# Latent attention with a gated product: who rounds the rope weights, how key weights are centred, how attended rows are turned, and the order of the start

### Which function is being tuned?

```python
xn = layernorm(x)                                    # x: 1024 x 512
q = rms_norm(xn @ wq_a.T, q_norm_w) @ wq_b.T         # latent 192, 32 heads of 128 + 64 (rope)
q_pe = rope(q[..., 128:])
kv = xn @ wkv_a.T                                    # 64 latent + 64 rope
k_pe = rope(kv[..., 64:])
kv_up = rms_norm(kv[..., :64], kv_norm_w) @ wkv_b.T  # 32 heads of 128 key + 128 value
scores = (q_nope @ k_nope.T + q_pe @ k_pe.T) / sqrt(192)
probs = softmax(where(causal, scores, min))
s = (probs @ v).reshape(1024, 4096) @ wo.T
g = silu(xn @ dequantised(W_q, zeros, scales, scale2, mask).T + bias)
out = x + s * g
```

### Which lines change?

ScalarE's rounding of the rope weights moves to GpSimd, ahead of the two rests that GpSimd forms. The key weights arrive already as columns; TensorE multiplies them with a matrix of 1/512, which gives every column's mean on all partitions, and VectorE subtracts it. The two attended tiles of a pair lie side by side in one o_row, are turned in one transposition of 128 x 128, and are copied to o_t in two copies of 64 x 128. The latent product of the keys and the first query weights go ahead of the own rows' product; transfers and the stage orders of all engines are rearranged throughout (only their starts are shown).

```diff
-O_RING = 4
+O_RING = 2
...
-    o_row = [sb(f"o_row{i}", [P, KL]) for i in range(O_RING)]
+    o_row = [sb(f"o_row{i}", [P, 2, KL]) for i in range(O_RING)]
...
-        load_key_weights(); load_x(0); load_own(); load_x(1); load_x(2); load_x(3); load_query_weights(); load_pack(0)
-        load_own_tables(); load_pack(1); load_key_rope(0); load_pack(2); load_x(4); load_x_t(4); load_pack(3); load_x_t(5)
-        load_x_t(6); load_x(5); load_own_mask(); load_x(6); load_x_t(7); load_x(7); load_pack(4); load_key_rope(1)
-        load_pack(5); load_gate_tables(); load_pack(6); load_wv(0); load_gate_zeros(); load_gate_weights(); load_gate_mask()
-        load_pack(7); load_wv(1); load_gate_rows(); load_wo(0); load_wo(1); load_wo(2); load_wo(3); load_wo(4); load_wv(2)
-        load_wo(5); load_wv(3); load_wo(6); load_wo(7); store(0); store(1); stored()
+        load_key_weights(); load_x(0); load_x(1); load_x(2); load_x(3); load_own(); load_pack(0); load_key_rope(0)
+        load_query_weights(); load_own_tables(); load_pack(1); load_pack(2); load_x(4); load_x_t(4); load_x(5); load_pack(3)
...
-            pe.wait_ge(ot_taken, PAIRS_UNTIL[hg])
+            pe.wait_ge(ot_taken, 2 * PAIRS_UNTIL[hg])
...
         def attended_transposes(k):
 
             pe.wait_ge(o_taken, 2 * k + 2)
-            for i, u in enumerate(by_group(k)):
-                mm = pe.transpose(ps_pv[0:KL, i * P:(i + 1) * P], o_row[u % O_RING][:, :], ident[:, :])
-            mm.then_inc(ot_ready, 1)
+            pe.transpose(ps_pv[:, P:2 * P], o_row[k % O_RING][:, :, :].rearrange("p i c -> p (i c)"), ident[:, :]).then_inc(ot_ready, 1)
...
-                pe.wait_ge(ot_taken, u // 2)
+                pe.wait_ge(ot_taken, u)
...
         def warm_up(products):
 
-            pe.wait_ge(ident_ready, 2)
+            pe.wait_ge(share_ready, 1)
             for _ in range(products):
-                pe.transpose(ps_t[0][:, 0:P], ident[:, :], ident[:, :])
-
-        def keep_warm(products):
-
+                pe.matmul(ps_t[0][:, 0:P], share[:, :], share[:, :], start=True, stop=True)
+
+        def keep_warm(products, place):
+
+            dst = (ps_pv[:, 3 * P:4 * P], ps_short[:, 3 * P:4 * P], ps_t[0][:, 0:P])[place]
             for _ in range(products):
-                pe.transpose(ps_pv[:, 3 * P:4 * P], ident[:, :], ident[:, :])
+                pe.transpose(dst, ident[:, :], ident[:, :])
...
-        def key_weight_transposes():
-
-            pe.wait_ge(wkva_step, 3)
+        def key_weight_means():
+
+            pe.wait_ge(wkva_in, 16)
             for k in range(KT):
-                mm = pe.transpose(ps_y[:, k * P:(k + 1) * P], wkva[:, k * P:(k + 1) * P], ident[:, :])
-            mm.then_inc(wkva_t_ready, 1)
+                mm = pe.matmul(ps_y[:, 0:P], share[:, :], wkva[:, k, :], start=k == 0, stop=k == KT - 1)
+            mm.then_inc(wkva_mean_ready, 1)
...
-        warm_up(16); row_transposes(0); keep_warm(4); key_weight_transposes(); keep_warm(3); row_transposes(1); keep_warm(6)
-        row_transposes(2); keep_warm(3); key_product(0); row_transposes(3); own_transposes(); key_product(1); key_product(2)
-        key_product(3); own_products(); query_weights(0); query_latent_transposes(); query_weights(1); queries(0)
-        query_weights(2); queries(1); key_transposes(0); query_transposes(0); queries(2); query_weights(3); query_transposes(1)
-        key_product(4); key_product(5); scores(0); query_transposes(2); key_product(6); scores(1); queries(3); scores(2)
-        prob_transposes(0); key_product(7); prob_transposes(1); query_weights(4); scores(3); query_transposes(3)
-        prob_transposes(2); weighted_latents(0); prob_transposes(3); weighted_latents(1); scores(4); queries(4); scores(5)
-        query_weights(5); key_transposes(1); scores(6); attended_transposes(0); prob_transposes(4); query_transposes(4)
-        scores(7); weighted_latents(2); weighted_latents(3); prob_transposes(5); scores(8); queries(5); attended_transposes(1)
-        query_weights(6); scores(9); weighted_latents(4); prob_transposes(6); weighted_latents(5); query_transposes(5)
+        warm_up(8); key_weight_means(); row_transposes(0); key_product(0); row_transposes(1); row_transposes(2)
+        row_transposes(3); key_product(1); key_product(2); key_product(3); own_transposes(); query_weights(0); own_products()
+        keep_warm(6, 1); query_latent_transposes(); query_weights(1); queries(0); keep_warm(4, 0); query_weights(2); queries(1)
+        key_product(4); query_transposes(0); queries(2); key_transposes(0); query_transposes(1); query_weights(3)
+        key_product(5); scores(0); query_transposes(2); key_product(6); scores(1); queries(3); scores(2); prob_transposes(0)
...
-        def round_rope_weights(j):
-            wait_pack(act, j)
-            if j >= 2:
-                act.wait_ge(qp_ready, j - 1)
-            act.copy(b_hi[j % 2][:, :, :, KL:HW], pack_parts(j)[3]).then_inc(pe_hi, 1)
...
-            hg, (low, high) = PAIR_HEADS[k], [GROUP[u] for u in by_group(k)]
+            hg = PAIR_HEADS[k]
             if k == 0:
                 act.wait_ge(o_cleared, 2)
             if hg >= 2:
                 act.wait_ge(vp_ready, 2 * (hg - 1))
-            act.copy(o_t[hg % 2][0:KL, low:high + 1:high - low, :, :].rearrange("p t h r -> p t (h r)"),
-                     ps_pv[0:KL, 0:2 * P].rearrange("p (t c) -> p t c", t=2)).then_inc(ot_taken, 1)
+            for i in range(2):
+                act.copy(o_t[hg % 2][0:KL, GROUP[2 * k + i], :, :].rearrange("p h r -> p (h r)"),
+                         ps_pv[i * KL:(i + 1) * KL, P:2 * P]).then_inc(ot_taken, 1)
...
-            if u >= O_RING:
-                act.wait_ge(ot_ready, (u - O_RING) // 2 + 1)
-            act.activation(o_row[u % O_RING][:, :], latent_sum(u), ACT.Copy,
+            if u // 2 >= O_RING:
+                act.wait_ge(ot_ready, u // 2 - O_RING + 1)
+            act.activation(o_row[u // 2 % O_RING][:, u % 2, :], latent_sum(u), ACT.Copy,
...
-        def key_weights_taken():
-            act.wait_ge(wkva_t_ready, 1)
-            act.copy(wkva_c, ps_y[:, :].rearrange("p (k c) -> p k c", k=KT)).then_inc(wkva_ready, 1)
...
-        root_loaded(); own_deviations(); rows_taken(0); key_weights_taken(); rows_taken(1); rows_taken(2); own_taken()
-        rows_taken(3); key_squares(0); round_rope_weights(0); query_norm_squares(); key_scales(0); key_rope_columns(0)
-        query_latents_taken(); query_weights_taken(0); round_rope_weights(1); query_weights_taken(1); queries_taken(0)
...
+        root_loaded(); rows_taken(0); rows_taken(1); rows_taken(2); own_deviations(); rows_taken(3); key_rope_columns(0)
+        own_taken(); key_squares(0); key_scales(0); query_norm_squares(); query_weights_taken(0); query_latents_taken()
...
-        def key_weight_statistics():
-
+        def shares_set():
+            dve.memset(share[:, :], 1.0 / D).then_inc(share_ready, 1)
+
+        def key_weights_centred():
+
+            dve.wait_ge(wkva_mean_ready, 1)
             dve.wait_ge(wkva_in, 16)
-            dve.bn_stats(wkva_stat[:, :], wkva[:, :]).then_inc(wkva_step, 1)
-            dve.wait_ge(wkva_step, 1)
-            dve.bn_aggr(wkva_mv[:, :], wkva_stat[:, :]).then_inc(wkva_step, 1)
-
-        def key_weights_centred():
-            dve.wait_ge(wkva_step, 2)
-            dve.tensor_scalar(wkva[:, :], wkva[:, :], wkva_mv[:, 0:1], None, ALU.subtract).then_inc(wkva_step, 1)
+            dve.tensor_tensor(wkva_c, wkva, ps_y[:, 0:P].unsqueeze(1).to_broadcast([P, KT, P]), ALU.subtract).then_inc(wkva_ready, 1)
...
-        key_weight_statistics(); key_weights_centred(); own_statistics(); own_rows_normalised(); key_statistics(0)
-        key_statistics(1); key_statistics(2); key_statistics(3); key_sums(0); key_variances(0); key_norms(0); query_latents()
-        key_reciprocals(0); key_latents(0); query_latent_rests(); query_weight_rests(0); key_weights(0); query_weight_rests(1)
...
+        shares_set(); key_weights_centred(); key_statistics(0); key_statistics(1); key_statistics(2); key_statistics(3)
+        own_statistics(); key_variances(0); own_rows_normalised(); key_sums(0); key_norms(0); key_reciprocals(0)
+        key_latents(0); query_latents(); query_weight_rests(0); query_latent_rests(); key_weights(0); key_rope_scaled(0)
...
+            wait_pack(pool, j)
+            if j >= 2:
+                pool.wait_ge(qp_ready, j - 1)
+            pool.tensor_copy(hi[:, :, :, KL:HW], pack_parts(j)[3]).then_inc(pe_hi, 1)
             pool.wait_ge(pe_hi, j + 1)
             pool.tensor_tensor(lo[:, :, KL:HW], pack_parts(j)[3][:, 0], f32(hi[:, 0, :, KL:HW]), ALU.subtract).then_inc(pe_lo, 1)
...
         constants(); rope_weights(0); key_rows_turned(0); rope_weights(1); rope_weights(2); query_rows(2); rope_weights(3)
-        attended_cleared(); value_parts(0); rope_weights(4); key_rows_turned(1); query_rows(4); rope_weights(5)
```

(132 more changed lines are left out.)

66 lines of the change are left out of this document (1 added, 65 removed).

### Where does the old version spend its time?

The page is one execution under the profiler, slowest core; times in us unless marked ns, Lnnn a source line. Parts: engine busy times, 40 slices in busy tenths (PEclk is TensorE's granted clock), DMA queues, the critical chain, the costliest instruction groups (busy, mean ns, idle before and its releaser), DMA issues.

```text
span 147.2 us, 3482 instructions; the slowest of 8 cores (144.6 to 147.2 us)
## 1 busy us (share of the span) xinstructions
PE 137.1 (93%) x1238; PEld 121.1 (82%) x1238; DVE 120.3 (82%) x285; ACT 96.0 (65%) x246; POOL 84.3 (57%) x87
## 2 busy tenths in 40 slices
PE   5969959999989999999997999999999999999891
PEld 5959948899969798899886899998888988848691
DVE  0345479989897999989999989989987977986952
ACT  4035556559999999889895895577675795414500
POOL 4000365297358260199974038977786666799940
PEclk9999999999999999999999999999999999999999
DMA  4999999993899999500002970366357846243002
GB/s 144 159 325 308 313 291 266 300 354 151 273 231 235 334 321 307 163 2 0 0 9 36 258 272 9 73 216 151 134 174 203 239 110 194 91 156 134 0 0 71
DMA packets 6385, 25.78 MB, mean 175 GB/s; under 512 B 736, under 2 KB 1248, under 8 KB 4832
## 3 DMA queue, kind: packets, MB, share of 16 engines
q1 hardware_dynamic: 6368, 25.56, 58.4%
HBM read 25.30 MB, written 0.26 MB: 174 GB/s over the span
## 4 chain that ended last, share of the span: by engine, by line
PE 62%; DVE 10%; DMA 9%; ACT 9%; issue 6%; POOL 1%; SPq 1%; ACTq 0%; DVEq 0%
PE ps_t L569 8%; DMA wv<-x 5%; PE ps_long L457 4%; DMA wo_raw<-wo_t 4%; PE ps_long L459 4%; PE ps_long L458 4%; PE ps_gap L508 4%; PE ps_long L604 4%; PE ps_y L457 3%; PE ps_y L458 3%; PE ps_y L459 3%; PE ps_pv L588 2%; PE ps_pv L592 2%; PE ps_pv L589 2%; ACT p_short L756 2%
## 5 line engine op out<-in xcount | busy, mean ns | idle before, releaser
L1147 POOL TENSOR_TENSOR wo_lo<-wo_raw,wo_hi 128x512 fp32r<-128x512 f32 x11 | 14.7, 1351 | 11.2 <-DVE wo_hi L941 11.2
L1127 POOL TENSOR_TENSOR b_lo<-pack,b_hi 128x256 fp32r<-128x256 f32 x8 | 6.3, 789 | 22.7 <-ACT b_hi L728 22.5
L915 DVE TENSOR_TENSOR pt_lo_long<-ps_t,pt_hi_long 128x512 f16<-128x512 f32 (+3 forms) x32 | 17.3, 582 | 1.3 <-ACT pt_hi_long L767 1.1
L900 DVE CUSTOM_DVE_ANT_0 sm_long<-ps_long,causal 128x1024 f32<-128x1024 f32 (+3 forms) x16 | 16.2, 1015 | 1.6 <-PE ps_long L459 1.6
L767 ACT CAST pt_hi_long<-ps_t 128x512 f16<-128x512 f32 (+3 forms) x32 | 14.6, 510 | 4.0 <-PE ps_t L569 3.7
L756 ACT ACTIVATE p_long<-sm_long,row_min 128x1024 f32<-128x1024 f32 (+3 forms) x16 | 16.0, 1001 | 0.0
L569 PE MATMUL ps_t<-ident,p_long 128*128 128x128 f32 x104 | 14.4, 276 | 0.1
L776 ACT ACTIVATE o_row<-ps_pv,row_rcp 128x64 f32<-128x64 f32 x32 | 9.1, 319 | 6.2 <-PE ps_pv L592 6.0
L457 PE MATMUL ps_long<-k_hi,q_hi 128*128 128x512 f32 (+2 forms) x32 | 12.4, 386 | 0.0
L569 PEld LDWEIGHTS ps_t<-ident,p_long 128*128 128x128 f32 x104 | 11.5, 141 | 0.6 <-issue 0.2
L459 PE MATMUL ps_long<-k_hi,q_lo 128*128 128x512 f32 (+2 forms) x32 | 11.3, 352 | 0.0
(11 more groups left out here) (277 smaller groups left out, 475.3 us busy)
## 6 DMA issues: line engine op xcount, KB each, us to landing
wo_raw<-wo_t SPq DMA_DIRECT2D x8, 1024.0 KB, 6.2
pack<-q_pack SPq DMA_DIRECT2D x8, 768.0 KB, 10.2
wv<-x SPq DMA_DIRECT2D x4, 256.0 KB, 7.4
wo_raw<-x SPq DMA_DIRECT2D x4, 256.0 KB, 6.8
x_t<-x_cols SPq DMA_DIRECT2D x4, 256.0 KB, 6.9
wo_raw<-w_scale SPq DMA_DIRECT2D x1, 1024.0 KB, 6.5
wv<-wv_t SPq DMA_DIRECT2D x4, 256.0 KB, 8.8
wo_raw<-w_zero SPq DMA_DIRECT2D x1, 1024.0 KB, 11.4
```

The costliest lines, as they stand in the source:

```text
L900: dve.tensor_tensor_reduce(masked[:, 0:width], ps[:, start:start + width], causal[:, S - width:S], -SCALE, -MASKED, ALU.add, ALU.min, row_ ...
L915: dve.tensor_tensor(lo[:, cols], ps_t[k % 2][:, 0:width], hi[:, cols], ALU.subtract).then_inc(pt_done, 1)
L1147: pool.tensor_tensor(w_lo, w, f32(w_hi), ALU.subtract).then_inc(wo_done, 1)
```

### How long did it take before?

| what | before |
|---|---|
| time, median of 2 runs | 150.34 us (148.77 to 151.92) |
| profiled execution | 148.99 us, span of its slowest core 147.2 us |
| TensorE (PE) busy | 137.1 us, 93% |
| VectorE (DVE) | 120.3 us, 82% |
| ScalarE (ACT) | 96.0 us, 65% |
| GpSimd (POOL) | 84.3 us, 57% |
| granted TensorE clock, cores | 0.988 to 1.000 |
| HBM read | 25.30 MB |

### What happened to the run time?

Change in run time: -0.82%.

| what | before | after |
|---|---|---|
| time, median | 148.95 us (22 runs) | 147.68 us (23 runs) |
| ratio of after to before | | 0.9918, 95% interval 0.9894 to 0.9942 |
| profiled execution | 148.99 us | 147.42 us |
| spans of its eight cores | 144.6 to 147.2 us | 143.2 to 145.5 us |

The change makes the kernel faster by 0.8%, 1.2 us (0.0082 x 148.95), where 2.8 us were forecast. The time lies in the stated range; the gain is 1.6 us short of the forecast. The ratio leaves out the few executions in which the cores of a die ran slower; the medians are over all.

What follows compares the result with a forecast made beforehand. TensorE's columns were taken to bound the kernel from 9.4 us on, except in 34 to 42 and 60 to 80 us. Gains of 3.4 us less 0.6 us took 2.8 us off 148.99, giving 146.2 us, range 144.0 to 149.0 us.

Steps and rivals of the forecast that it cites:

- the start: Up to the first queries: no wait for key weights, a 0.93 us hole closed, own-row product about 1 us later; net 0.3 us.
- the 1.8 us for the transpositions: Sixteen of 32 attended transpositions leave the chain at 0.11 us each, nearly all where TensorE sets the pace: 1.8 us.
- the roundings: Of eight roundings taken off ScalarE, two or three lie in 34 to 42 us, which ScalarE bounds: 1.0 us.
- the new start and order: 0.3 us net at the start, and perhaps 0.3 us from the rearranged middle, 60 to 80 us.
- 0.6 us off for new waits on GpSimd: Deduction of 0.6 us: GpSimd pays eight copies of some 1 us each while it has room.
- The rival: GpSimd's roundings delay queries 1 to 3 by 1 us each, later own rows add 1.5 us: 151.7 us; slower 0.05.

### Why was the prediction wrong?

The kernel became 1.2 us faster (ratio 0.9918, interval 0.9894 to 0.9942), and 2.8 us were forecast. **The main cause of the missing 1.6 us: the first two loads of output weights start too late for the stages that the change moved ahead.** They wait until GpSimd has multiplied the gate weights with scales and mask, at 76.0 to 76.8 us. The first takes 4.8 to 7.1 us, different from core to core, and VectorE, in its fixed order, wants it 5.9 us after it starts; before the change it wanted it 7.0 us after. The second starts 1.4 us behind and takes 9.8 to 13.2 us. So on four of the eight cores VectorE waits for one or more of the first three loads, the stretch from the seventh queries to the ninth rounding of output weights takes 40.0 to 41.2 us there for 39.0 on the others, and the slowest core is the time.

With the same work in another order on GpSimd, so that the first load starts at 72.6 us on the slowest core and the second at 74.1, the ratio fell from 0.9918 to 0.9824 (interval 0.9785 to 0.9863), which is 1.4 us, the stretch took 38.7 to 38.9 us on all cores, and the spans of the cores went from 143.2 to 145.5 us to 142.8 to 143.6 us. Competition with the kernel's other transfers is not the cause by itself: with the gate rows and the second value weights ahead of the loads the wait for the second load went, the first took up to 7.7 us, and the ratio stayed at 0.9938.

Which core is slow follows a pattern. In each pair of neighbouring cores (0 and 1, 2 and 3, 4 and 5, 6 and 7) one core's first load is quick and the other's slow: 5.3 and 6.3, 4.8 and 6.2, 5.2 and 6.0, 5.4 and 7.1 us in the changed kernel, and in all eight profiled executions, of the kernel before too, the two differ by 0.6 to 3.0 us. Which of the two is slow changes. The Trainium skill, HBM Reference, Specifications (TRN2), states that two cores share the bandwidth of one HBM domain. The pattern fits that, but no run here has one core of a pair alone, so the reason is not shown.

That the kernel with the early loads gains 2.6 us, nearly the forecast, is chance. Its first queries come 1.3 us earlier than before (19.6 for 20.9 us, mean of the cores), where 0.3 us was forecast for the start; and behind the seventh queries, where most of the 1.8 us for the transpositions was to come, it is only 1.0 us shorter. Taken apart one by one, the changed kernel gives 0.4 us for the single transposition, 0.8 us for the roundings and nothing for the new start and order, against forecasts of 1.8, 1.0 and 0.6 us. Each of these three contains waits for the loads, so they are not to be added to the 1.4 us.

Step by step:

- **TensorE's columns bind the kernel from 9.4 us on, and sixteen transpositions fewer at 0.11 us give 1.8 us.** This step failed: the price of one, 0.11 us, was right, but most of the freed time did not come off the path. Put into the kernel before alone, the single transposition made it slower by 0.6% (ratio 1.0062); taken out of the changed kernel it moved the ratio from 0.9918 to 0.9947, 0.4 us, with intervals that overlap. On the cores that wait for none of the first three loads it is worth 0.6 us: 0.8 us after the ninth rounding of output weights and 0.2 us before the seventh queries, less 0.4 us lost in between. In that part VectorE is busy for 19.49 of 20 us (60 to 80 us); that it is the reason for the 0.4 us is argued, not shown. A TensorE that looks full in the busy column still waited, and waited more when its work shrank: 1.1 us of new waits for VectorE's rests and ScalarE's copies to o_t. Nor was it without holes from 9.4 us on: in the kernel before it was busy for 1.99 of the 3.70 us from 18.4 to 22.1 us.
- **Two or three roundings off ScalarE, which bounds 34 to 42 us, are worth 1.0 us.** Near in size only together with the new order: undone there, at places chosen for that run, they cost 0.8 us (0.9947 to 1.0001). Moved alone in the kernel before they made it slower by 0.4% (1.0042): the time from first to fifth queries grew from 20.4 us to over 21, and TensorE waited 0.8 us for VectorE where it had waited 0.5 to 0.6 us for an exponential, and 0.2 to 1.2 us more for VectorE at two other places. The chain of waits ran through ScalarE in 34 to 42 us, but taking work from it moved the wait to VectorE.
- **The start gives 0.3 us net, since the own rows' product comes 1 us later.** Wrong in sign at that product: it starts 0.9 us earlier (15.08 for 15.98 us). The first queries start at 19.2 to 20.2 us for 19.9 to 22.2, 1.3 us earlier in the mean. But the lead can be lost again: with the new start and order and neither of the other two parts the ratio is 1.0001, as the time from the fifth to the seventh queries then grows from 17.6 to 18.7 us, ScalarE rounding the rope weights at chosen places of the new order. Whether other places would keep the lead was not run.
- **0.6 us off for new waits on GpSimd, which has room.** This step failed too, and it is the one behind the main cause. GpSimd has room over the span (61% busy), not between 59 and 76.5 us: there it is busy for 16.25 of 17.50 us, waits for no other engine once it has begun at 59.5 us, is the chain, and ends ahead of a load. The eight roundings were not dear: 0.69 us each, where 1 us was assumed, and the one in this part takes the place of a wait of 1.2 us for ScalarE that GpSimd had there before, so that from the seventh queries to the first load it is 19.0 to 19.1 us in both kernels. What was missing is that VectorE wants the load about 1 us sooner after the seventh queries than before. The waits cost the 1.4 us of the main cause, not 0.6.
- **The rival, that GpSimd's roundings hold up queries 1 to 3 by 1 us each and the own rows come 1.5 us later**, did not come: the own rows come earlier, and even with the roundings moved alone the stretch from first to fifth queries is only some 1 us longer, with the waits on VectorE.

One step of reading would have helped: at 76 to 80 us ask what the loads of output weights wait for and how long before their use they start. In the profile before, 7.0 us lie between on most cores, for a load that takes up to 7.3 us, and one core already waits 0.3 us for it. There was no slack on a slow core for any time that VectorE and TensorE gain on GpSimd.

### What carries over to other kernels?

Before counting a gain, look for transfers whose start hangs on an engine that the change doesn't speed up, and compare their slack with their slowest landing over all cores, not with the median of one. Free a buffer when its last reader is done, not when the stage is: here one wait moved from the last product to the last read, with three products put behind it, was worth 1.4 us, about as much as the whole change. A column taken off a TensorE that is 93% busy was worth a third of its time here at best, beside a VectorE that is 83% busy. Test a part alone in the old order and undone in the new one: both parts lost when put in alone, and in the new order the roundings paid, and the transposition paid at most a little.

### What did the runs show of the hardware?

- VectorE can take three times as long beside a busy GpSimd. The product of q_row with the tables (128x256, both inputs in SBUF), on VectorE of the changed kernel: first with GpSimd idle, then beside its gate products.

```profile
25.28 0.43 DVE L968 TENSOR_TENSOR turn_a<-q_row,rows_own 128x256 f32<-128x256 f32 x1
...
74.00 1.35 DVE L968 TENSOR_TENSOR turn_a<-q_row,rows_own 128x256 f32<-128x256 f32 x1
```

TensorE then waits 1.5 us for these rows on that core. GpSimd's own product of that size took 0.73 us at 27.5 us and 1.24 us at 59.5 us; what ran beside it was not varied. The Trainium skill, GPSIMD Engine Reference, Specifications, says that GpSimd's SBUF interfaces are shared with VectorE, with contention for instructions of two SBUF inputs; the trace agrees, 1.35 us for 0.43.

- The clock of one core can fall to the lower level alone. In the profiled execution with GpSimd's roundings moved alone, all four cores of the second die (4 to 7) were granted 0.81 of full speed from about 17 to 20 us, and TensorE stood on each of them for 0.24 to 0.36 us before its transpositions at 17.5 to 17.9 us and for 0.66 to 0.67 us before the first queries. Cores 5, 6 and 7 then had the full clock. Core 4 had 0.50 until about 23.6 us, which is the level of 1.2 GHz for 2.4, and its products, which start 0.23 us apart at full clock, started 0.43 us apart. So a stand of the same length was followed by the fall on one core and by the full clock on three. The stretch from 19 to 24 us on core 4:

```profile
19.00:24.00 5.00, 4.34 (x18) 3.70 (x18) 3.69 (x10) 1.46 (x5) 4.55 (x7) 0.61 1.00 344
```
